# Reordering the work ahead of the scans, and a two-part expert choice with rows marked on ScalarE and VectorE

**Profile.** The page is one execution under the profiler, slowest core; times in us unless marked ns, Lnnn a source line. Parts: engine busy times, 40 slices in busy tenths (PEclk is TensorE's granted clock), DMA queues, the critical chain, the costliest instruction groups (busy, mean ns, idle before and its releaser), DMA issues.

```text
span 3233.3 us, 43945 instructions
## 1 busy us (share of the span) xinstructions
PE 2959.5 (92%) x11164; PEld 1851.9 (57%) x11164; DVE 2757.9 (85%) x2074; ACT 2302.6 (71%) x5804; POOL 2762.6 (85%) x1184
## 2 busy tenths in 40 slices
PE   5899999999999999999999999999999997389998
PEld 4555555565566556555555555555555554256665
DVE  1999999999999999999999999999999999733232
ACT  4778878777777777787777787777787776434443
POOL 3999999999999999999999999999999998433433
PEclk7999999999999999999999999999999999689999
DMA  5333333333333333333333333333333322312221
GB/s 163 115 126 132 132 131 121 124 122 131 130 130 109 123 123 121 127 131 131 129 130 125 131 131 128 123 124 118 128 131 132 124 106 103 76 50 62 61 62 49
DMA packets 72410, 375.30 MB, mean 116 GB/s; under 512 B 17739, under 2 KB 42885, under 8 KB 55493
## 3 DMA queue, kind: packets, MB, share of 16 engines
q1 hardware_dynamic: 63748, 351.30, 31.2%
q0 software_dynamic: 8512, 22.46, 2.4%
HBM read 343.01 MB, written 30.71 MB: 116 GB/s over the span
## 4 chain that ended last, share of the span: by engine, by line
PE 37%; DVE 33%; issue 14%; ACT 12%; POOL 2%; DVEq 1%; DMA 0%; ACTq 0%; SPq 0%; POOLq 0%
DVE da_ps L1115 21%; PE y_ps L958 10%; PE misc L899 7%; ACT da_ps L776 6%; DVE dbu_s L1115 6%; PE up_ps L1039 4%; DVE hc L1126 4%; PE y_ps L953 4%; PE dn_ps L1064 3%; PE up_ps L1045 3%; POOL dbu_s L546 1%; PE misc L911 1%; PE misc L928 1%; PE y_ps L970 1%; PE at_ps L1055 1%
## 5 line engine op out<-in xcount | busy, mean ns | idle before, releaser
L546 POOL TENSOR_TENSOR dbu_s<-rows_bc,du 128x1644 f32<-128x1644 f32 x512 | 1727.1, 3387 | 35.0 <-POOL hp L558 26.7
L776 ACT ACTIVATE da_ps<-delta,a_neg 128x274 f32<-128x274 f32 x3072 | 1340.9, 479 | 401.0 <-DVE hc L1126 316.1
L1115 DVE TENSOR_TENSOR_SCAN da_ps<-da_ps,dbu_s 128x825 f32<-128x825 f32 x704 | 1313.7, 1866 | 61.2 <-ACT da_ps L776 61.1
L958 PE MATMUL y_ps<-hc,ident 128*128 128x512 f32 (+1 forms) x2816 | 1163.4, 544 | 66.1 <-DVE hc L1126 66.0
L958 PEld LDWEIGHTS y_ps<-hc,ident 128*128 128x128 f32 x2816 | 534.1, 199 | 561.5 <-issue 415.5
L1126 DVE TENSOR_TENSOR hc<-da_ps,rows_bc 128x822 f32<-128x822 f32 x704 | 714.7, 1015 | 75.0 <-PE y_ps L958 2.8
L1115 DVE TENSOR_TENSOR_SCAN dbu_s<-da_ps,dbu_s 128x825 f32<-128x825 f32 x320 | 597.2, 1866 | 12.8 <-ACT da_ps L776 12.8
L558 POOL TENSOR_TENSOR hp<-dbu_s,rows_bc 128x822 f32<-128x822 f32 x320 | 569.8, 1781 | 35.8 <-DVE dbu_s L1115 35.7
L953 PE MATMUL y_ps<-hp,ident 128*128 128x512 f32 (+1 forms) x1280 | 504.6, 516 | 0.0
L953 PEld LDWEIGHTS y_ps<-hp,ident 128*128 128x128 f32 x1280 | 249.8, 195 | 209.6 <-issue 166.3
L899 PE MATMUL misc<-hx,inT 96*128 96x274 f32 x1152 | 281.6, 399 | 2.1 <-DVE diag_d L1095 1.5
(11 more groups left out here) (154 smaller groups left out, 3047.4 us busy)
## 6 DMA issues: line engine op xcount, KB each, us to landing
rows_bc<-bc_rows SPq DMA_DIRECT2D x128, 2192.0 KB, 8.9
xt<-in_patches SPq DMA_DIRECT2D x32, 591.0 KB, 3.8
h<-h_s SPq DMA_DIRECT2D x32, 222.8 KB
xh<-h SPq DMA_DIRECT2D x32, 222.8 KB
rows<-xh SPq DMA_DIRECT2D x32, 148.5 KB
rows<-xh SPq DMA_DIRECT2D x32, 147.0 KB
rows_bc<-in_w_head SPq DMA_DIRECT2D x1, 4096.0 KB, 12.1
rows<-xh SPq DMA_DIRECT2D x32, 115.5 KB
```

What stands on the lines that cost most here:

```text
L546: gp.tensor_tensor(dbu_s[:, s:s + 2, :, 1:LP], b_all[k][:, n:n + 2, :].unsqueeze(2).to_broadcast([128, 2, J, L]), du[:, k, :, :].unsqueeze ...
L776: e = act.activation(da_ps[:, u % 2, LP * j + 1:LP * j + LP], delta[:, k, j, :], ACT.Exp, scale=a_neg[:, J * k + j, n:n + 1])
L958: mm = pe.matmul(y_ps[:, a:b], ident[:, :], hc[:, (dve_units(0, u) + 2 * ND * p) % RING, a:b], start=False, stop=last)
L1115: dve.tensor_tensor_scan(o, a, b, 0.0, ALU.mult, ALU.add).then_inc(scan_ok, 1)
```

**Timings so far.**

| what | value |
|---|---|
| median time | 3237.0 us |
| profiled execution | 3235.09 us, span 3233.3 us |
| mean granted clock of TensorE | 0.944 |
| busy: TensorE, VectorE, ScalarE, GpSimd | 2959.5, 2757.9, 2302.6, 2762.6 us |
| VectorE: scan in PSUM, scan in SBUF, product with C | 1313.7, 597.2, 714.7 us |
| last logits of the router copied | 2774.83 us |
| place of every row known, one-hot stage begins | 2792.8 us |
| is_tile beside GpSimd's work, and without it (VectorE) | 2.48, 0.79 us |
| first gather issued | 2842.61 us |

**Reference program.**

```python
h = tok(x)                                 # 16x16 patches -> 192 features, class token, position; 32 x 197 rows
h = concat([h, txt], axis=1)               # 32 x 274 rows of 192
h = h + attn(layernorm(h))                 # selective scan, 384 channels x 16 states, two directions
# attn: xz = x @ in_proj.T; u = silu(conv3(x_conv)); per direction: dt, B, C = u @ x_proj.T
#       delta = softplus(dt @ dt_proj.T + b);  state = state*exp(delta*A) + delta*u*B;  y = sum_n state*C + u*D
#       out = ((y_forward + y_backward) * z) @ out_proj.T
route = softmax(layernorm(h) @ router_w + router_b)          # 8 experts, one is chosen per row
h = h + (silu(x @ w1[e]) * (x @ w2[e])) @ w3[e] * max(route) # e = argmax(route), hidden size 512
```

**Change tried.** Ahead of the scans, the two embedding matmul groups "e" of the second batch are put between the "x" and "dt" groups of the first batch, its layer norm is cut at its fifth operation (the rest follows the first softplus), and ScalarE writes the first exponentials before the last two "p" results are taken. At the end, the expert choice is made for the first 90 row tiles before the last batches' results are in, and for the last 6 after them. GpSimd's subtraction is gone: ScalarE makes |row - column| in eight activations per group, with the row number as bias, then Relu, for 10 of the 12 groups; VectorE writes the one-hot matrix of groups 4 and 8 by one comparison. The table of each tile's expert (texp) is made after group 0, not after group 11. Declarations of buffers were moved around as well.

```diff
+        DVE_ROWS = [NG // 3, 2 * NG // 3]
+
+        def act_groups(g):
+
+            return g - sum(1 for v in DVE_ROWS if v < g)
...
-        ROUTE_HOT = 7
-        ROUTE_PROB = 9
-        ROUTE_SLOT = 27
+        ROUTE_HOT = 14
+        ROUTE_PROB = 16
+        ROUTE_SLOT = 34
+        ROUTE_TEXP = 42
...
-        BEFORE = [(0, u) for u in first_uses(0)] + [(0, u) for u in FRONT] + [(1, u) for u in first_uses(1)]
+        FIRST = first_uses(0)
+        BEFORE = [(0, u) for u in FIRST] + [(0, u) for u in FRONT if u[0] == "x"] + [(1, u) for u in FIRST if u[0] == "e"] \
+            + [(0, u) for u in FRONT if u[0] != "x"] + [(1, u) for u in FIRST if u[0] == "t"]
...
-            gp.wait_ge(route, ROUTE_SLOT)
-            for g in range(NG):
-                c = GT * g
-                if g >= 2:
-                    gp.wait_ge(row_ok, 2 * g - 2)
-                gp.tensor_tensor(row_d[g % 2][:, :, :], cols[:, :].unsqueeze(1).to_broadcast([128, GT, 128]),
-                                 row_f[:, c:c + GT].unsqueeze(2).to_broadcast([128, GT, 128]), ALU.subtract).then_inc(dist_ok, 1)
...
-                if kind == "dt":
+                if kind == "p" and j == 1 and k == 1:
+                    act.wait_ge(pads, 2)
+                    exps(0, 0)
+                take(c, c % 2, kind, j, k, b, b)
+                if kind == "x" and j == 2:
                     for step in range(4):
-                        sigmoid(0, step, c - 1)
-                take(c, c % 2, kind, j, k, b, b)
+                        sigmoid(0, step, c)
                 if kind == "p" and j == 2:
                     soft(0, k, 0)
                     soft(0, k, 1)
+                    if k == 0:
+                        norm1(1, 5, LN_OPS, before_number(1, "e", 1))
                 if kind == "e" and j == 1:
-                    norm1(b, 0, LN_OPS, c)
-            act.wait_ge(pads, 2)
-            exps(0, 0)
+                    norm1(b, 0, LN_OPS if b == 0 else 5, c)
...
-            act.wait_ge(route, 4)
+            act.wait_ge(route, 11)
             act.activation(lt[:, :, :], lt[:, :, :], ACT.Exp).then_inc(rexp, 1)
+            act.wait_ge(route, ROUTE_SLOT)
             for g in range(NG):
-                act.wait_ge(dist_ok, g + 1)
-                act.activation(row_d[g % 2][:, :, :], row_d[g % 2][:, :, :], ACT.Abs).then_inc(row_ok, 1)
-                act.wait_ge(row_ok, 2 * g + 1)
+                if g in DVE_ROWS:
+                    continue
+                n = act_groups(g)
+                if n >= 2:
+                    act.wait_ge(row_ok, 2 * n - 2)
+                for c in range(GT):
+                    e = act.activation(row_d[n % 2][:, c, :], cols[:, :], ACT.Abs, scale=-1.0,
+                                       bias=row_f[:, GT * g + c:GT * g + c + 1])
+                e.then_inc(row_ok, 1)
+                act.wait_ge(row_ok, 2 * n + 1)
                 if g >= 2:
                     act.wait_ge(inv_ok, g - 1)
-                act.activation(pick_row[g % 2][:, :, :], row_d[g % 2][:, :, :], ACT.Relu, scale=-1.0, bias=1.0).then_inc(row_ok, 1)
+                act.activation(pick_row[g % 2][:, :, :], row_d[n % 2][:, :, :], ACT.Relu, scale=-1.0, bias=1.0).then_inc(row_ok, 1)
...
-                pe.wait_ge(row_ok, 2 * g + 2)
+                if g in DVE_ROWS:
+                    pe.wait_ge(same_row, DVE_ROWS.index(g) + 1)
+                else:
+                    pe.wait_ge(row_ok, 2 * act_groups(g) + 2)
...
+            def choose(a, z):
+
+                n = z - a
+
+                def over(x):
+                    return x[:, a:z].unsqueeze(2).to_broadcast([128, n, E])
+
+                step(dve.tensor_tensor(lg[:, a:z, :], lg[:, a:z, :], rb_s[:, :].unsqueeze(1).to_broadcast([128, n, E]), ALU.add))
+                step(dve.tensor_reduce(lmax[:, a:z], lg[:, a:z, :], AX.X, ALU.max))
+                step(dve.tensor_tensor(lt[:, a:z, :], lg[:, a:z, :], over(lmax), ALU.subtract))
+                step(dve.scalar_tensor_tensor(onehot[:, a:z, :], lt[:, a:z, :], 0.0,
+                                              prio[:, :].unsqueeze(1).to_broadcast([128, n, E]), ALU.is_equal, ALU.mult))
+                step(dve.tensor_reduce(best[:, a:z], onehot[:, a:z, :], AX.X, ALU.max))
+                step(dve.tensor_tensor(best[:, a:z].rearrange("p (b t) -> p b t", t=3),
+                                       best[:, a:z].rearrange("p (b t) -> p b t", t=3),
+                                       outside[:, :].unsqueeze(1).to_broadcast([128, n // 3, 3]), ALU.add))
+                step(dve.tensor_tensor(chosen[:, a:z, :], onehot[:, a:z, :], over(best), ALU.is_equal))
+
+            dve.wait_ge(misc_free, number(B, 0))
             dve.wait_ge(wr_in, 16)
             dve.wait_ge(consts, CONSTS)
-            step(dve.tensor_tensor(lg[:, :, :], lg[:, :, :], rb_s[:, :].unsqueeze(1).to_broadcast([128, NT, E]), ALU.add))
-            step(dve.tensor_reduce(lmax[:, :], lg[:, :, :], AX.X, ALU.max))
-            step(dve.tensor_tensor(lt[:, :, :], lg[:, :, :], over_e(lmax[:, :]), ALU.subtract))
-            step(dve.scalar_tensor_tensor(onehot[:, :, :], lt[:, :, :], 0.0,
-                                          prio[:, :].unsqueeze(1).to_broadcast([128, NT, E]), ALU.is_equal, ALU.mult))
-            step(dve.tensor_reduce(best[:, :], onehot[:, :, :], AX.X, ALU.max))
-            step(dve.tensor_tensor(best[:, :].rearrange("p (b t) -> p b t", t=3), best[:, :].rearrange("p (b t) -> p b t", t=3),
-                                   outside[:, :].unsqueeze(1).to_broadcast([128, B, 3]), ALU.add))
-            step(dve.tensor_tensor(chosen[:, :, :], onehot[:, :, :], over_e(best[:, :]), ALU.is_equal))
+            choose(0, NT - 6)
+            dve.wait_ge(misc_free, number(B, 0) + len(AFTER))
+            choose(NT - 6, NT)
...
-            step(dve.memset(texp[:, :], 0.0))
-            for e in range(1, E):
-                step(dve.scalar_tensor_tensor(texp[:, :], start_f[:, :], ends[0:1, e:e + 1], texp[:, :],
-                                              ALU.is_ge, ALU.add))
+                if g in DVE_ROWS:
+                    dve.tensor_tensor(pick_row[g % 2][:, :, :], cols[:, :].unsqueeze(1).to_broadcast([128, GT, 128]),
+                                      row_f[:, c:c + GT].unsqueeze(2).to_broadcast([128, GT, 128]), ALU.is_equal).then_inc(same_row, 1)
+                if g == 0:
+                    step(dve.memset(texp[:, :], 0.0))
+                    for e in range(1, E):
+                        step(dve.scalar_tensor_tensor(texp[:, :], start_f[:, :], ends[0:1, e:e + 1], texp[:, :],
+                                                      ALU.is_ge, ALU.add))
+                    assert done[0] == ROUTE_TEXP
+                    dve.tensor_copy(texp_i[:, :], texp[:, :]).then_inc(idx_ok, 1)
...
-            dve.tensor_copy(texp_i[:, :], texp[:, :]).then_inc(idx_ok, 1)
```

More of the change, by code:

```diff
@@ L146, in early_fusion_kernel @@
         lt = sb(s3, "lt", [128, NT, E])
+        onehot = sb(s3, "onehot", [128, NT, E])
         lmax = sb(s3, "lmax", [128, NT])
+        held = sb(s3, "held", [128, 48 + J * D])
+        chosen = sb(s3, "chosen", [128, NT, E], bf16)
         best = sb(s3, "best", [128, NT])
         prob = sb(s3, "prob", [128, NT])
-        onehot = sb(s3, "onehot", [128, NT, E])
-        chosen = sb(s3, "chosen", [128, NT, E], bf16)
         place = sb(s3, "place", [128, NT, E])
@@ L242, in early_fusion_kernel @@
         same_ok = sem("same_ok")
-        dist_ok = sem("dist_ok")
+        same_row = sem("same_row")
         prob_out = sem("prob_out")
@@ L607, in scatter @@
                                       o_s[t % NOS][:, :], None).then_inc(o_out[t % NOS], 16)
-            gp.wait_ge(idx_ok, 3)
+            gp.wait_ge(idx_ok, 4)
             for p in range(2):
@@ L1148, in step @@
                 dve.wait_ge(route, done[0])
-            def over_e(x):
-                return x.unsqueeze(2).to_broadcast([128, NT, E])
-            dve.wait_ge(misc_free, number(B, 0) + len(AFTER))
+            def choose(a, z):
[12 more added lines that the diff above has]
+                step(dve.tensor_tensor(chosen[:, a:z, :], onehot[:, a:z, :], over(best), ALU.is_equal))
```

**Effect.** The edit saved 0.89% of the run time.

The changed kernel takes 3207.65 us (median of four runs, 3204.45 to 3208.79) against 3236.97 (3230.79 to 3238.73) of the kernel before on the same chip: ratio 0.9911, 95% interval 0.9894 to 0.9928, 29.3 us less. The two profiled executions lie 27.5 us apart (3235.09 and 3207.59). The prediction was 3210.5 us, 3205 to 3217.

The account below looks back on a forecast made before the run. The scans, bound by VectorE, keep their instructions; gains of 9.4 us ahead of them, 4.3 in the choice and 13.1 in the one-hot stage sum to 26.8, so 3210.2 us. Predicted 3210.5 us, range 3205 to 3217.

Parts of the forecast that it names:

- The one-hot stage: Marking of rows behind the choice, 48.4 us before: without GpSimd, 35.3 us with the last matmuls, a gain of 13.1 us.
- The reason given: One-hot stage: without GpSimd beside it VectorE needs 1.43 us for pick_tile and 0.8 for is_tile, 2.2 a group.
- ScalarE as the new limit at 3.4 us a group: One-hot stage: eight activations of 128 columns at 0.28 us and a Relu make 3.4 us a group, 34 for ten.
- The choice: Expert choice behind the scans: seven steps, 6.2 us, shrink to about 1.9 us for six tiles; gain 4.3 us.
- The price of a step: Expert choice: each step for six tiles as short as the 76-element step of 0.30 us.
- The start of the first scan: Ahead of the scans: first scan starts at 62.9 instead of 72.32 us, when GpSimd's first pair is there; gain 9.4 us.
- the credit to the early exponentials: Ahead of the scans: with ScalarE's exponentials ahead of the second batch's embedding and layer norm, the first scan gains 9.4 us.
- What is given back: First units of the scans: GpSimd stays just ahead of VectorE, which may take back a microsecond.
- The feared loss of 1 us in every batch: Rival, scans: GpSimd sets every batch's pace, 1 us in each of 32; with short activations about 3256 us; slower 0.02.

**Why the prediction was right, and where its terms missed.**

**Main cause.** The kernel is 29.3 us faster because three chains of short operations outside the scans got shorter, and little is given back: 1.5 us in the first batch and 0.6 at the first gather. With each part alone in the kernel before, the medians fell by 10.3 us (order ahead of the scans), 5.4 us (choice in two parts) and 14.0 us (rows marked without GpSimd), together 29.7. In the timelines the same three stages give 12.3, 4.3 and 12.8 us.

**The one-hot stage was forecast at 13.1 us and gave 12.76.** The reason given, that VectorE was slowed by GpSimd's subtraction beside it, was put to the test: with the subtraction put back into the changed kernel, into a buffer that nobody reads or waits for, the stage went from 35.6 to 50.9 us and pick_tile (one of VectorE's two operations for each of the 12 groups; is_tile is the other) from 1.43 to 3.00 us. Most of that growth, 10.6 us, is in the seven short steps of the expert table, which in the kernel before stood behind the last subtraction, so its size doesn't carry over. The size in the kernel before is in its own trace: is_tile took 2.06 us on average and not 0.79, pick_tile 1.82 and not 1.43, some 20 us more in the stage, with VectorE idle for 0.4 us. So the gain doesn't come from a shorter relay between engines but from taking GpSimd away from beside VectorE; only part of the 20 us is gained, as ScalarE becomes the limit.

About 1 us of the 12.76 is the expert table, which no longer stands at the end of the stage (estimated from the ends of the last matmuls and of the table, 2840.15 and 2841.15 us).

The Trainium skill, SBUF — State Buffer, section "Who interferes with whom", states that a VectorE instruction with two SBUF inputs contends with a GpSimd instruction that reads SBUF, for a shared port pair, and that whoever comes second is blocked until the other is done. By that rule operations with two inputs in SBUF are affected; the trace agrees: is_tile, pick_tile and the expert table's steps grew, and ScalarE's activations stayed at 2.43 us. Two inputs are not the whole condition here: the cast of the table's 76 numbers, with one input, grew as well beside GpSimd, from 0.19 to 1.78 us.

**ScalarE as the new limit at 3.4 us a group** was right: 3.44 us, of which 2.44 for eight activations of 128 columns, and TensorE's waits in the stage are 27.0 us for ScalarE's rows (14.1 of them a wait that began before the stage) against 4.7 for VectorE's tiles.

**The choice was forecast at 4.3 us and gave 4.26.** Seven steps on 48 numbers per partition take 1.9 us instead of 6.2 on 768; the other 90 tiles lie in the 14.05 us that VectorE waited before. The price of a step was taken from a row of 0.30 us, and seven of those are 2.1 us and not 1.9; the steps took 0.17 to 0.21 us each, so the term came out right by luck in its size, though its mechanism was right.

**The start of the first scan was forecast at 9.4 us and gave 12.3.** The prediction was right that the scan would then wait for GpSimd's first product, and wrong on when that comes: it held it at 59.55 us, where it was in the kernel before, and it came at 56.60. These 2.95 us are the whole miss.

The embedding, put where TensorE waited between the "x" and "dt" groups, not only fills idle time, it keeps TensorE at its higher clock: the granted clock of the stretch with the dt and bc matmuls went from 0.55, near the lower level of 1.2 GHz, to 1.00, 2.4 GHz. TensorE had stood idle for 6.5 us just before these matmuls in the kernel before and for 2.0 us in the changed one, and the twelve matmuls went from 5.72 to 3.14 us. With matmuls that nobody needs in the same place, and the old order, the matmuls also took 3.14 us, GpSimd's first product started 21.00 us after the last x result was taken (23.65 before, 21.05 in the changed kernel), and the first scan came 2.6 to 2.9 us sooner after that result. The clock's gain is shown in the stage alone: the whole time, 3233.07 against 3233.62 us, can't resolve it. The Trainium skill, TensorE: Matmul & The Clock Gate, section "What's actually happening", states that the throttled clock is the default and that activity lifts it; by that rule filler would do as well as useful work, and this trace agrees, 3.14 us in both.

A second step was wrong without moving the number, the credit to the early exponentials: with the embedding moved and the exponentials left at the end, the first scan came 24.56 us after the last x result, 24.51 with them early. Once the embedding is out of the way ScalarE is done before GpSimd's product in either order.

**What is given back was named, with a microsecond, but left out of the sum; it was 1.5.** With the first scan 12 us earlier GpSimd has no slack in the first batch, and the batch takes 86.2 us instead of 84.7 in the changed kernel, as it does with only the part ahead of the scans. In the changed kernel a scan 13.6 us behind the first waits 1.38 us for GpSimd's product with B. With only the part ahead of the scans it is instead the product with z at the end of the batch that waits, 1.68 us where it waited 0.24 before, for a sum that needs GpSimd's last product. The feared loss of 1 us in every batch didn't come: from the end of the first batch to the end of the last one the two kernels take 2602.73 and 2602.64 us (other profiled executions 2599.6 to 2607.1). That rival was put at 3256 us; its own terms, 3237.0 + 32 - 9.4 - 4.3, give 3255.3.

The terms as measured: 12.26 - 1.50 + 4.26 + 12.76 - 0.64 + 0.26 for the rest = 27.4 us by the spans; the forecast was 26.8. The forecast had no term for the first gather, which came 0.64 us later behind the one-hot stage. That the sum is so close is partly luck: the term ahead of the scans was 2.9 us too small, and the two losses, 2.1 us together, and the one-hot stage's missing 0.3 nearly cancelled it.

**What to carry to other kernels.**

In a chain of short operations, look at what runs beside an engine and not only at what it waits for: a VectorE operation that takes 2.48 us in nine of twelve rows and 0.79 in the first and the last two was telling of GpSimd, and an operation taken off GpSimd took some 20 us off its neighbour VectorE and put 9.4 on ScalarE (24.6 to 34.0 us busy in the stage). Work moved into TensorE's idle time can pay twice, since the matmuls behind it run at the clock that it has kept up (here 5.72 to 3.14 us for twelve); add that to the sum. When an operand is freed early, recompute the time of the other operand too, and credit the gain to the one that was last.

**What the runs showed of the hardware that was not expected.**

- Short VectorE operations suffer most beside GpSimd: seven steps on one partition and 76 numbers took 2.21 us alone and 12.85, 1.84 a step, beside GpSimd's subtractions of 128x1024. The subtractions themselves took 2.23 us on average there.
- GpSimd issued its first gather later where it had rested longest: 2.07 and 2.08 us behind the first step after the one-hot stage where it had been idle for 50.4 and 54.6 us, and 1.43 or 1.44 us where it had been idle for 10.2 to 25.8 us. It cost the changed kernel 0.64 us; that the rest is the cause was not tried.
- Executions with the same scan instructions differ among the scans: from the first scan to the end of the last batch 2684.4 us in two profiled executions of kernels with the old order, 2687.5 in a third and 2692.5 in a fourth, the one with the extra matmuls. No cause was found for it, and it is as large as the effects of single steps in this study.
